# Turning the FFN down product round: weights as the moving operand, expert weights applied per token

### What is the reference?

```python
def _moe(x, gate_w, w_up, w_down, expert_bias):            # layer 0, hidden 256 an expert
    scores = jax.nn.sigmoid(xf @ gate_w.T)
    _, sel = jax.lax.top_k(scores + expert_bias, 2)
    for e, wu, wd in experts:
        w_t = jnp.sum(jnp.where(sel == e, top_scores, 0.0), axis=-1)
        xe = xf * w_t[:, None]
        acc = acc + jnp.square(jax.nn.relu(xe @ wu.T)) @ wd.T

def _L1_ffn_ref(x, W_gate, W1, b1, W2, b2):                # layer 1, hidden 512 an expert
    gate = jnp.einsum('bsd,de->bse', x, W_gate)
    mask = softmax(jnp.where(gate >= kth_largest, gate, -inf))
    h = jax.nn.relu(jnp.einsum('bsd,edh->bseh', x, W1) + b1)
    y = jnp.einsum('bseh,ehd->bsed', h, W2) + b2
    return (y * mask[..., None]).mean(axis=-2)

x = x + 0.5 * ffn0(layernorm(x)); x = x + attn0(layernorm(x)); x = x + 0.5 * ffn0(layernorm(x))
x = x + 0.5 * ffn1(layernorm(x)); x = x + attn1(layernorm(x)); x = x + 0.5 * ffn1(layernorm(x))
```

### What does the change do?

The operands of the down product change places: blocks of h (128 hidden x 128 tokens) are the stationary operand, and the down weights move, 128 columns at a time, so that y comes out as token by channel. The relu no longer scales; each expert's y is left in one of two PSUM banks and VectorE adds it, times the token's weight, to a running sum (`weigh`). Every second relu is ScalarE's, h_lo is made by VectorE in fewer steps of layer 0, layer 1 keeps relu's output as h, and b2 is added by a matmul for each expert. The normalised x is transposed a second time, into bank 1, for the gate. The bias tables of attn1 are loaded in two lots at other points, a few waits between VectorE instructions use another semaphore, and all four TURNS strings are new.

```diff
-NU, NS, NH = 2, 3, 4
+NU, NR, NH = 2, 3, 4
 DOWN_LAG = 3
-LO_EVERY = (2, 4)
+WEIGH_LAG = 4
+RELU_EVERY = (2, 2)
+GATING_AFTER = ((1, 2, 3), (0, 1, 2))
+LO_EVERY = (8, 4)
...
 TURNS = {
...
+def by_scalar(f, j):
+    return j % RELU_EVERY[f.layer] == 1
+
+def relu(f, m, j):
+    return m.r[:, j % NR, :] if f.layer == 0 else m.h[:, j % NH, :]
+
+def completes(f, j):
+    return 0 <= j < f.nj and 2 * (j + 1) % f.nb == 0
...
 def ffn_pe(nc, pe, s, g, f, n, c):
...
-    def spread_weights(two):
-        if two:
-            pe.wait_ge(s.wb_copied, c * E // 2 + two)
-        for i in range(2):
-            last = mm(s.ps[:, 2, i * T:(i + 1) * T], g.pick[0:WR, 2 * two + i:2 * two + i + 1].broadcast_to([WR, P]), m.wT[0:WR, :], start=True, stop=True)
-        last.then_inc(s.wb_full, 1)
...
-        y = s.ps[:, 3, 0:T]
-        last = j == f.nj - 1
+        e, first, last = 2 * j // f.nb, 2 * j % f.nb == 0, 2 * (j + 1) % f.nb == 0
+        if first and e >= 2:
+            pe.wait_ge(s.weighted, c * (E - 1) + e - 1)
...
+        y = s.ps[:, 2 + e % 2, 0:T].rearrange("p (t d) -> p t d", d=D)
         for i in range(2):
-            k, h = 2 * j + i, m.h_hi[:, j % NH, i * T:(i + 1) * T]
-            mm(y, f.down_hi[:, k, :], h, start=k == 0, stop=False)
-            mm(y, f.down_lo[:, k, :], h, start=False, stop=False)
+            for t in range(ST):
+                h = m.h_hi[:, j % NH, i * T + t * P:i * T + (t + 1) * P]
+                mm(y[:, t, :], h, f.down_hi[:, 2 * j + i, :], start=first and i == t == 0, stop=False)
+                mm(y[:, t, :], h, f.down_lo[:, 2 * j + i, :], start=False, stop=False)
         yield
         lo_ready(pe, s, f, c, j)
         for i in range(2):
-            k, h = 2 * j + i, m.h_lo[:, j % NH, i * T:(i + 1) * T]
-            q = mm(y, f.down_hi[:, k, :], h, start=False, stop=last and i == 1 and f.b2 is None)
+            for t in range(ST):
+                h = m.h_lo[:, j % NH, i * T + t * P:i * T + (t + 1) * P]
+                q = mm(y[:, t, :], h, f.down_hi[:, 2 * j + i, :], start=False, stop=last and i == t == 1 and f.b2 is None)
+        if last and f.b2 is not None:
+            q = mm(y[:, :, :], g.pick[0:WR, e:e + 1].broadcast_to([WR, P]), f.b2[0:WR, :].unsqueeze(1).broadcast_to([WR, ST, D]),
+                   start=False, stop=True)
         q.then_inc(s.down_done, 1)
...
     yield from norm_pe(nc, pe, s, g, n)
+    for t in range(ST):
+        i = nc.tensor.transpose(s.ps[:, 1, t * P:(t + 1) * P], s.norm.xn[:, t, :], g.ident[:, :])
+    i.then_inc(s.xT_again, 1)
...
-    for t in range(ST):
-        i = nc.tensor.transpose(s.ps[:, 2, t * P:(t + 1) * P], m.yT[:, t * P:(t + 1) * P], g.ident[:, :])
...
 def ffn_act(nc, act, s, g, f, n, c):
...
-        nc.scalar.copy(m.wb[:, two % 2, :], s.ps[:, 2, :]).then_inc(s.wb_copied, 1)
...
     for j in range(f.nj):
+        if by_scalar(f, j):
+            yield
+            relu_waits(act, s, f, c, j)
+            if f.layer == 0:
+                i = nc.scalar.activation(relu(f, m, j), s.ps[:, j % NU, :], ACT.Relu)
+            else:
+                for k in range(2):
+                    i = nc.scalar.activation(relu(f, m, j)[:, k * T:(k + 1) * T], s.ps[:, j % NU, k * T:(k + 1) * T], ACT.Relu,
+                                             bias=f.b1[:, 2 * j + k:2 * j + k + 1])
...
-        if f.layer == 0 or not by_vector(f, j):
+        nc.scalar.activation(m.h_hi[:, j % NH, :], relu(f, m, j), ACT.Square if f.layer == 0 else ACT.Copy).then_inc(s.hi_full, 1)
+        if f.layer == 0:
...
-            nc.scalar.activation(m.h[:, j % NH, :], m.scaled[:, j % NS, :], rounded).then_inc(s.h_full, 1)
-    nc.scalar.copy(m.yT[:, :], s.ps[:, 3, 0:T]).then_inc(s.yT_ready, 1)
+            nc.scalar.activation(m.h[:, j % NH, :], relu(f, m, j), ACT.Square).then_inc(s.h_full, 1)
...
 def ffn_dve(nc, dve, s, g, f, link, n, c):
...
+    def activate(j):
+        relu_waits(dve, s, f, c, j)
         if f.layer == 0:
-            i = v.scalar_tensor_tensor(out=m.scaled[:, j % NS, :].rearrange("p (k t) -> p k t", t=T),
-                                       in0=s.ps[:, j % NU, :].rearrange("p (k t) -> p k t", t=T), scalar=0.0,
-                                       in1=wb.unsqueeze(1).broadcast_to([P, 2, T]), op0=ALU.max, op1=ALU.mult)
+            i = v.tensor_scalar(relu(f, m, j), s.ps[:, j % NU, :], 0.0, None, ALU.max)
         else:
             for k in range(2):
-                i = v.scalar_tensor_tensor(out=m.scaled[:, j % NS, k * T:(k + 1) * T], in0=s.ps[:, j % NU, k * T:(k + 1) * T],
-                                           scalar=f.b1[:, 2 * j + k:2 * j + k + 1], in1=wb, op0=ALU.add, op1=ALU.mult)
+                i = v.tensor_scalar(relu(f, m, j)[:, k * T:(k + 1) * T], s.ps[:, j % NU, k * T:(k + 1) * T], f.b1[:, 2 * j + k:2 * j + k + 1], 0.0,
+                                    ALU.add, ALU.max)
...
+    def weigh(e):
+        dve.wait_ge(s.down_done, J0 + (e + 1) * f.nb // 2)
...
+        for t in range(ST):
+            before, after = (s.x if e == 0 else m.ysum)[:, t, :], (s.x if e == E - 1 else m.ysum)[:, t, :]
+            i = v.scalar_tensor_tensor(out=after, in0=s.ps[:, 2 + e % 2, t * D:(t + 1) * D], scalar=m.w[:, t, e:e + 1], in1=before,
+                                       op0=ALU.mult, op1=ALU.add)
+        i.then_inc(s.weighted if e < E - 1 else s.x_done, 1)
...
+    later = gating()
+    for j in range(f.nj + WEIGH_LAG):
+        if j in GATING_AFTER[f.layer]:
+            yield
+            next(later, None)
+        if j < f.nj and not by_scalar(f, j):
+            yield
+            activate(j)
...
-            for s in streams:
-                sp.wait_ge(s.x_done, 3)
-            for table, curve in ((table_k, 0), (table_q, 2)):
+            for table, curve, loaded in ((table_q, 2, load_q), (table_k, 0, load_k)):
+                for s in streams:
+                    sp.wait_ge(s.up_full if table is table_q else s.down_done, 2 * f0.nj)
```

More of the change, by code:

```diff
@@ L90 @@
     "vector": (
[L91 to L94, removed]
+        "000433333330033002001130110333310100312231021101101000010111101101100010001000010001000000101011111111111111"
@@ L95 @@
+        "111000000000000000000001000110001001000101111001110100110000110110001110010110100111101011100010100101000100"
+        "000000110101010010110111001010101111010110110111000100101110110110101111001100011100111111110011011111010101"
+        "111011111"),
     "scalar": (
-        "002222020220200000100000130300031011131101111111011131010000013133111111000000000000000000100111011111110111"
-        "111101101001000010000000100001101110111011111010111000010000010000100001010011010001100101101111011100110000"
@@ L98 @@
-        "111111111111110111100000000000000000000010010111111111110111111111101010000100000001000000101010001001110011"
-        "10010111101111111111111111"),
+        "202220020200021000302110001000011313311111111113100031000001311111100000000300000000001001111101111101111011"
+        "100010100000000000001100100000111101100100111101000101100110000000111101110011100001111111111001101000001001"
+        "010000000100001100111100000001001001111011111101110111101110011010010100001111111111011110101111111111"),
@@ L106 @@
[L106 to L109, removed]
+        "000000210001101000000000111111101001001101011111010111111000000000000010001101100111010001000111000101101000"
@@ L110 @@
+        "011000111011100111011011101100110100000000000000000101100010100010101000100100101011110100110010010001000000"
+        "100101110001100011000000000101011101011111110111000011111100110011100110001100011011000101111000111000000111"
+        "111100001100010110011101011110110011000111000111100111000111111001111000000011100101100101000000010101010101"
+        "11111111101011111101101001111011011011111111111111111"),
 }
@@ L180, in norm_act, with counted, steps @@
     nc.scalar.copy(s.norm.xT[:, :], s.ps[:, 0, 0:T]).then_inc(s.xT_ready, 1)
-FFN_SEMS = ("link xsplit_ready gate_psum gate_in gate_exp w_ready wT_psum wT_ready wb_full wb_copied up_full scaled_full hi_full "
-            "h_full lo_vector lo_pool down_done y_full yT_ready y_psum")
+FFN_SEMS = ("link xT_again xsplit_ready gate_psum gate_in gate_exp w_ready up_full r_vector r_scalar hi_full h_full "
+            "lo_vector lo_pool down_done weighted")
 def first_step(f, c):
     return c * f.nj if f.layer == 0 else 2 * f.other_nj + (c - 2) * f.nj
+def counted(chosen):
+    def steps(f, c, j, mine):
+        each = [chosen(f, k) == mine for k in range(f.nj)]
+        return (c if f.layer == 0 else c - 2) * sum(each) + sum(each[:j + 1])
+    return steps
@@ L197, in by_vector @@
 def by_vector(f, j):
     return j % LO_EVERY[f.layer] == 0 or j == f.nj - 1
-def lo_steps(f, c, j, vector):
-    each = [by_vector(f, k) == vector for k in range(f.nj)]
-    return (c if f.layer == 0 else c - 2) * sum(each) + sum(each[:j + 1])
+def by_scalar(f, j):
+    return j % RELU_EVERY[f.layer] == 1
```

(202 more changed lines are left out.)

73 lines of the change are left out of this document (16 added, 57 removed).

### Where does the old version spend its time?

One profiled execution on the slowest core, in us unless ns is written; L12 is line 12 of the kernel. 1 busy time (PEld: TensorE's weight loads), 2 busy tenths in 40 slices (PEclk: granted clock), 3 DMA queues, 4 the chain that ended last, 5 costly groups with the idle time before them and its releaser, 6 DMA issues.

```text
span 297.8 us, 5928 instructions; the slowest of 8 cores (295.5 to 297.8 us)
## 1 busy us (share of the span) xinstructions
PE 262.1 (88%) x1992; PEld 225.5 (76%) x1992; DVE 216.9 (73%) x776; ACT 195.3 (66%) x397; POOL 146.4 (49%) x189
## 2 busy tenths in 40 slices
PE   2399698878899879989999999978989599999995
PEld 1399588557566669789999999937556388999995
DVE  3799776589734467788878778967986549888672
ACT  2586798675574459588758768418658637689572
POOL 2033087831899406043657996333314406556752
PEclk9999779675555599999999999977556759999998
DMA  7889980000000000000599960000000000000000
GB/s 150 192 168 196 339 142 15 1 1 2 0 3 0 0 2 1 2 0 1 85 136 137 136 77 3 0 0 2 2 0 2 1 0 2 1 2 1 2 19 20
DMA packets 15711, 13.75 MB, mean 46 GB/s; under 512 B 1904, under 2 KB 13632, under 8 KB 15680
## 3 DMA queue, kind: packets, MB, share of 16 engines
q1 hardware_dynamic: 15680, 13.36, 25.6%
HBM read 12.04 MB, written 1.31 MB: 45 GB/s over the span
## 4 chain that ended last, share of the span: by engine, by line
PE 64%; DVE 10%; ACT 6%; SPq 6%; issue 4%; POOL 4%; DMA 4%; DVEq 0%; ACTq 0%; POOLq 0%
PE s_banks L232 7%; PE s_banks L262 6%; PE s_banks L534 6%; PE s_banks L234 6%; PE s_banks L233 6%; PE s_banks L256 6%; PE s_banks L257 6%; DMA ffn_down_raw<-in_down 4%; PE s_banks L590 3%; PE s_banks L541 3%; DVE s_junk L765 2%; PE s_banks L242 2%; SPq L1010 2%; PE s_banks L552 2%; PE s_banks L562 2%
## 5 line engine op out<-in xcount | busy, mean ns | idle before, releaser
L363 POOL TENSOR_TENSOR s_h_lo<-s_h,s_h_hi 128x512 fp32r<-128x512 f32 x56 | 75.5, 1357 | 79.5 <-ACT s_h L345 76.1
L340 ACT ACTIVATE s_h_hi<-s_scaled 128x512 fp32r<-128x512 f32 x96 | 59.7, 630 | 20.4 <-DVE s_scaled L391 12.7
L391 DVE SCALAR_TENSOR_TENSOR s_scaled<-s_banks,b,s_wb 128x256 f32<-128x256 f32 x128 | 54.1, 476 | 11.9 <-PE s_banks L234 11.1
L232 PE MATMUL s_banks<-s_x_hi,ffn_up_hi 128*128 128x256 f32 x192 | 58.6, 305 | 4.7 <-DVE ffn_up_lo L1025 4.1
L233 PE MATMUL s_banks<-s_x_lo,ffn_up_hi 128*128 128x256 f32 x192 | 56.0, 292 | 0.0
L234 PE MATMUL s_banks<-s_x_hi,ffn_up_lo 128*128 128x256 f32 x192 | 56.0, 291 | 0.0
L256 PE MATMUL s_banks<-s_h_hi,ffn_down_hi 128*128 128x256 f32 x192 | 50.6, 287 | 0.0
L257 PE MATMUL s_banks<-s_h_hi,ffn_down_lo 128*128 128x256 f32 x192 | 49.4, 281 | 0.0
L345 ACT ACTIVATE s_h<-s_scaled 128x512 f32<-128x512 f32 x76 | 47.2, 622 | 0.0
L232 PEld LDWEIGHTS s_banks<-s_x_hi,ffn_up_hi 128*128 128x128 f32 x192 | 38.6, 201 | 6.8 <-issue 4.9
L262 PE MATMUL s_banks<-s_h_lo,ffn_down_hi 128*128 128x256 f32 x192 | 39.0, 286 | 3.0 <-DVE s_h_lo L401 2.9
(11 more groups left out here) (162 smaller groups left out, 518.3 us busy)
## 6 DMA issues: line engine op xcount, KB each, us to landing
ffn_up_raw<-in_up SPq DMA_DIRECT2D x4, 512.0 KB, 12.0
ffn_down_raw<-in_down SPq DMA_DIRECT2D x4, 512.0 KB, 12.3
table_k<-curves_dram SPq DMA_DIRECT2D x16, 128.0 KB, 6.9
table_q<-curves_dram SPq DMA_DIRECT2D x16, 128.0 KB, 9.8
ffn_up_raw<-in_up SPq DMA_DIRECT2D x4, 256.0 KB, 7.2
ffn_down_raw<-in_down SPq DMA_DIRECT2D x4, 256.0 KB, 8.2
curves_dram<-s_curves SPq DMA_DIRECT2D x4, 256.0 KB, 14.5
wqkv<-in_wqkv SPq DMA_DIRECT2D x2, 192.0 KB, 3.5
```

What stands on the lines that cost most here:

```text
L232: mm(u, f.up_hi[:, k, :], m.x_hi[:, :], start=True, stop=False)
L340: nc.scalar.activation(m.h_hi[:, j % NH, :], m.scaled[:, j % NS, :], rounded).then_inc(s.hi_full, 1)
L363: nc.gpsimd.tensor_tensor(m.h_lo[:, j % NH, :], m.h[:, j % NH, :], m.h_hi[:, j % NH, :].bitcast(fp32), ALU.subtract).then_inc(s.lo_pool, 1)
L391: i = v.scalar_tensor_tensor(out=m.scaled[:, j % NS, k * T:(k + 1) * T], in0=s.ps[:, j % NU, k * T:(k + 1) * T], scalar=f.b1[:, 2 * j + k: ...
```

### How fast was the old version?

| | |
|---|---|
| time, median of 3 runs | 299.21 us (298.8 to 299.42) |
| span of the profiled execution, slowest core | 297.8 us (the others 295.5 to 297.7) |
| PE busy | 262.1 us, 88% |
| DVE busy | 216.9 us, 73% |
| ACT busy | 195.3 us, 66% |
| POOL busy | 146.4 us, 49% |
| chain that ended last | PE 64%, DVE 10%, ACT 6%, SyncE's queue 6%, POOL 4%, DMA 4%, issue 4% |
| mean granted TensorE clock | 0.84 to 0.87 |

### Faster or slower?

New time over old: 1.182, so slower.

| | before | after |
|---|---|---|
| median | 299.28 us (298.8 to 299.42) | 357.1 us (353.42 to 365.82) |
| ratio of undisturbed runs | | 1.182, 95% interval 1.178 to 1.186, so about +54 us |

A forecast was written before the change was run, and what follows sets the result against it. The prediction took TensorE to bound the kernel around the change; +21 (down product) - 2 (other TensorE work) - 10 (waits) - 1 (tail) = +8 us gave 307 us, range 286 to 320, with slower at 0.61.

The forecast's parts named there:

- TensorE bounds the kernel where the change acts: Around the change PE is busy 25.0 of 25 us; the down product holds 18% of the chain, about 54 us.
- The price of a 128-column matmul, 0.082 us: In the down product, two matmuls of 128 columns cost 0.164 us where one of 256 cost 0.118.
- +21: Down product on the chain: 54 us become about 75 with twice as many matmuls, so +21 us.
- The share of the down product on the chain was taken as fixed: Only the down product's 54 us on the chain were scaled for the dearer matmuls, to about 75 us.
- -2 of TensorE: On PE, 64 weight-spreading matmuls (7.6 us) go; 32 for b2 and 16 short transposes come: net about -2 us.
- -10 of waits from lighter engines: FFN stages: VectorE and ScalarE some 20 us lighter, relu starts earlier, gating chain leaves stage starts: 10 us less waiting.
- -1 of the tail: At the kernel's end, the copy and transposes of yT go, saving 1 us.
- The rival: Down product: 0.082 us belongs to transposes, two 128-column matmuls cost what one did; about 287 us; faster given 0.36.

The follow-up runs named there:

- the kernel with 64-column matmuls: The kernel before with each down matmul cut into four of 64 columns over the same down block, 2304 in all; measured 712.4 us.

### Why the prediction named the right cause and was far off in size

The main cause: turning the down product round replaced 576 matmuls of 256 columns by 1152 of 128, and in a row of such fp32r matmuls, each with its load of a 128x128 block of weights, one starts every 0.11 us (0.21 at half clock), however few columns move: the loads stand that far apart with 256, 128 and 64 moving columns alike. That put the down product's time on the chain from 54 to 125 us. The kernel before with nothing changed but each down matmul cut into two of 128 columns took 356.4 us, +57; the kernel after with as many 256-column matmuls as before took 295.0 us.

Point by point:

- **TensorE bounds the kernel where the change acts, and the down product holds 54 us of the chain: right.** PE had 64% of the chain before and has 80% after.
- **The price of a 128-column matmul, 0.082 us: this step failed.** The forecast took it from a run of sixteen 128x128 transposes in the trace of before. A down matmul of the same width costs 0.111 us. With the transposes replaced by plain matmuls on the same operands, the distance went from 0.080 and 0.084 us to 0.105 and 0.111, and at half clock from 0.14 to 0.21: the form of the instruction made the transposes cheap, not the width. At the measured price two halves cost 0.222 us where one whole cost 0.118, so the 54 us on the chain become 102, not 75: +48 in place of +21.
- **The share of the down product on the chain was taken as fixed: a second, smaller miss.** Of 576 matmuls at 0.118 us, 68 us in all, 54 stood on the chain. With the product dearer, nearly all 1152 matmuls (128 us) stood on it: 125 us. That TensorE became the bound where it had waited for others is read from the chain: with the halves alone, the part of it that is not the down product shrank from 244 to 228 us. What was an upper bound, the whole increase of 60 us of TensorE's time, is close to what was measured (+54, and +57 with the halves alone).
- **-13 us for all the rest (-2 of TensorE, -10 of waits from lighter engines, -1 of the tail): over-sized.** Measured with the down product in as many matmuls of 256 columns as before, the rest of the change gives -4.6 us (ratio 0.975 to 0.991). With 128 columns it gives less: the whole change has the ratio 1.182 (1.178 to 1.186), the halves alone 1.189 (1.184 to 1.194), some 2 us apart, and the two intervals overlap. VectorE and ScalarE became about 10 us lighter each, from 216.9 to 206.6 and from 195.3 to 184.8, not 20.
- **The rival, that the 0.082 us belongs to the transposes, that two matmuls of 128 columns then cost what one of 256 does, and the kernel takes about 287 us: its first half held and its conclusion fell.** The price was that of transposes alone, but a plain matmul costs more than it, not less; even 64 columns cost 0.11 us.

The Trainium skill, TensorE: Matmul & The Clock Gate, section "LDWEIGHTS (loading the stationary operand)", gives a load's time in ns as its columns divided by 1.2, whatever the contraction. For 128 columns that makes an estimate of 107 ns; the loads here are 0.11 us apart at full clock, which agrees, but 0.21 at half clock. The same page, section "Back-to-back issue gap", gives about 81 ns for a sustained stream of load and matmul pairs at 128 columns: the transposes here (0.080) agree, this kernel's fp32r matmuls (0.111) do not, and the measurement decides.

A fixed cost of 0.11 us for every matmul, whatever its weights, is ruled out by the attention's own matmuls in the kernel after (core 2, full clock):

```profile
276.67 0.86 PE L546 MATMUL s_banks<-s_probs,s_v 128*32 128x256 f32 x16
277.46 0.39 PE L602 MATMUL s_banks<-s_q2T,s_kT 26*128 26x256 f32 x3
```

These have blocks of 32 weight columns, write four different ranges of output partitions and move 256 or 128 columns; sixteen take 0.79 us, 0.049 each.

What stays open: how one load's time goes with the number of weight columns, as those sixteen run side by side and no run changed the width of a block alone; whether the load by itself or the pair of load and matmul takes the 0.11 us; and why the transposing form is faster.

### What carries over to other kernels?

Before narrowing the moving operand, compare the time that its columns take with the distance of the weight loads: here both were 0.11 to 0.12 us at 256 columns, so the cuts to 128 and to 64 saved next to nothing on a matmul and multiplied their number. Price an operation from rows of the same form; a transpose is not a sample of a matmul. Where a product must be turned round, widen what moves over each block, as putting the rounded part and the remainder of the weights side by side did here. That brought 357 us to 295, but with part of the corrections left out of the result, so it is no finished remedy: with the remainder of h for all tokens a step needs eight matmuls and not six, 192 more in all. At 0.11 to 0.12 us each they would add 21 to 23 us by estimate, and the kernel would be slower than the one before.

### What did the runs show of the hardware that was not expected?

- A plain fp32r matmul with a 128x128 block of weights has a floor that goes with the clock: 0.11 us at full clock and 0.21 at half, for 128 or 64 moving columns alike. Two matmuls in a row over the same block load it twice: with the down product of the kernel before cut in halves, PE and PEld both count 2568.
- The granted clock fell to half (0.50) in the kernel with 64-column matmuls while PE was busy all the time, with no idle time in the 7 us ahead of the fall (25 to 32 us). With the down product in halves of 128 columns, 1136 or more of the 1152 down matmuls began at full clock on each core. In the kernel after it was 1120 on core 2 but 1027 on core 7, where the clock stood at 0.50 from 256 to 307 us, with PE busy all of the 25 us from 275 to 300. The half clock, and not the count alone, made 712 us of the expected 450 to 490.
- In a row of eight, a 128x128 fp32r transpose costs 0.080 to 0.084 us at full clock, a plain matmul of the same operands 0.105 to 0.111.
